# Attention block and routed FFN on one core: bias rows made in the projection stage, first batch's values signalled apart, second batch and weights loaded later

**Profiler page.** How to read it: one execution, slowest core, us unless ns; L and a number is a source line. 1 busy time by engine, 2 the same in 40 slices (tenths; PEclk the granted TensorE clock), 3 DMA queues, 4 the chain that set the end, 5 groups by cost and what they waited for, 6 DMA issues and landing times. The chain is left out here.

```text
span 2191.3 us, 95992 instructions
## 1 busy us (share of the span) xinstructions
PE 2093.7 (96%) x41952; PEld 1003.6 (46%) x41968; DVE 1712.2 (78%) x2219; ACT 1109.0 (51%) x2095; POOL 1028.2 (47%) x1339
## 2 busy tenths in 40 slices
PE   7995999999999999999999999999997499999998
PEld 4562333333333333333333333333333266666665
DVE  5774888888888888888888888888885577777775
ACT  3563555555555555555555555555553244444444
POOL 2332666666666666666666666666662000000000
PEclk9997999999999999999999999999999699999999
DMA  5778121232322323123221232212100422222320
GB/s 156 233 238 175 23 51 24 47 48 39 53 24 48 47 38 54 24 48 47 39 53 24 48 48 41 51 24 48 24 14 15 144 68 82 82 82 78 84 86 32
DMA packets 313227, 141.48 MB, mean 65 GB/s; under 512 B 213764, under 2 KB 298372, under 8 KB 312756
## 3 DMA queue, kind: packets, MB, share of 16 engines
q1 hardware_dynamic: 294676, 118.47, 26.3%
q10 hardware_dynamic: 18208, 17.68, 2.7%
HBM read 91.44 MB, written 44.66 MB: 62 GB/s over the span
## 5 line engine op out<-in xcount | busy, mean ns | idle before, releaser
L780 PE MATMUL s_ps<-e_shift,stat_e 128*32 128x512 f16 x12288 | 848.8, 382 | 3.0 <-POOL stat_e L684 3.0
L746 DVE TENSOR_REDUCE neg_max<-s_ps 128x2 f32<-128x1024 f32 x512 | 627.1, 1225 | 246.7 <-PE s_ps L796 246.2
L680 POOL TENSOR_TENSOR stat_k<-q_rep,mask_b 128x128 f16<-128x128 f16 x1024 | 479.0, 499 | 512.4 <-PE s_ps L796 506.6
L712 ACT ACTIVATE probs<-s_ps,shift 128x512 f32<-128x512 f32 x1024 | 647.5, 683 | 48.6 <-ACT shift L708 1.5
L752 DVE STREAM_TRANSPOSE pt<-probs 128x1024 f32<-128x1024 f32 x513 | 633.2, 1234 | 0.0
L684 POOL TENSOR_TENSOR stat_e<-q_shift,mask_r 128x1024 f16<-128x1024 f16 x256 | 484.8, 1894 | 0.0
L780 PEld LDWEIGHTS s_ps<-e_shift,stat_e 128*32 128x32 f16 x12288 | 281.4, 96 | 438.5 <-issue 201.0
L812 PE MATMUL o_ps<-pt,vq 32*32 32x256 f32 x16992 | 393.9, 388 | 26.1 <-DVE pt L741 22.4
L708 ACT ACTIVATE shift<-neg_max 128x2 f32<-128x2 f32 x512 | 104.2, 204 | 617.0 <-DVE neg_max L746 617.0
L780 PE MATMUL s_ps<-k_rep,stat_k 128*32 128x512 f16 x4096 | 398.4, 379 | 0.0
L1049 POOL TENSOR_TENSOR rstd<-vare,half 128x4 f32<-128x4 f32 x16 | 16.1, 1006 | 427.9 <-DVE vare L1091 427.9
(11 more groups left out here) (156 smaller groups left out, 1853.2 us busy)
## 6 DMA issues: line engine op xcount, KB each, us to landing
k_rep<-qk_scratch SPq DMA_DIRECT2D x62, 256.0 KB, 5.2
qk_scratch<-qk SPq DMA_DIRECT2D x96, 128.0 KB
x_in<-in_x SPq DMA_DIRECT2D x19, 512.0 KB, 6.0
o_scratch<-o_acc SPq DMA_DIRECT2D x68, 128.0 KB, 3.6
v_scratch<-v_sb SPq DMA_DIRECT2D x16, 512.0 KB
vq<-v_scratch SPq DMA_DIRECT2D x64, 128.0 KB, 4.4
inv<-inv_scratch SPq DMA_DIRECT2D x32, 256.0 KB
pv<-o_scratch SPq DMA_DIRECT2D x32, 256.0 KB
```

Source lines behind the costliest of these rows:

```text
L680: last_ = nc.gpsimd.tensor_tensor(stat_k[:, slot, u], q, m, ALU.mult)
L712: nc.scalar.activation(probs[:, pp, u * T:(u + 1) * T], s_ps[:, pp, u], ACT.Exp, bias=shift[:, pp, u:u + 1], scale=SOFT).then_inc(exp_done, 1)
L746: nc.vector.tensor_reduce(neg_max[:, pp], s_ps[:, pp], AX.X, ALU.max, negate=True)\
L780: last_ = nc.tensor.matmul(s_ps[32 * g:32 * g + 32, half, u], stat(g), moving(g), start=start, stop=stop, skip_group_check=True)
```

**Old kernel.**

- time, median of 3: 2197.94 us (2192.51 to 2659.79)
- profiled execution: time / span: 2193.11 / 2191.3 us
- TensorE matmul busy: 2093.7 us (96%)
- VectorE busy: 1712.2 us (78%)
- ScalarE busy: 1109.0 us (51%)
- GpSimd busy: 1028.2 us (47%)
- granted TensorE clock, mean: 0.982

**Task.**

```python
mod = (silu(c) @ wmod).reshape(16, 6, 1, 256)
sa, ca, ga, sb, cb, gb = (mod[:, i] for i in range(6))
ga, gb = (sign(g) * max(abs(g), 0.25) for g in (ga, gb))
h = layernorm(x) * (1 + ca) + sa
x = x + ga * attention(h)            # relative positions; ends with O @ Wo + bo
h = layernorm(x) * (1 + cb) + sb
p = softmax(h @ router_w.T + router_b); mask = top4 blocks of p
r = relu(where(mask, h @ w1.T + b1, 0))
out = x + gb * (r @ w2.T + b2)
```

**Patch.** Tiles `bias_row` and `part` now live through the whole kernel and are filled in the projection stage, by VectorE, ahead of its loop over batches; the two bias copies are issued by SyncE there, behind the `e_shift` copies. In the FFN stage the values and the inverse sums of a batch count on `p_in`, its x and gate on `b_in`. The second batch is loaded after the first half of the weights is split; w1 is issued when the first batch's values are in, w2 when w1 is.

```diff
 # projection stage, SyncE
             for hp in (0, 1):
                 load_positions(sp, scr, keep["e_shift"][hp], hp, keep["e_in"][hp])
+            for n, w in enumerate(("bo", "b2")):
+                sp.dma_start(bias_full[:, n], io[w].rearrange("(a n) -> a n", a=1).to_broadcast([P, D]))\
+                    .then_inc(bias2_in, 16)
             sp.wait_ge(rows_ready, 1)
 # projection stage, VectorE
             low_part(nc.vector, keep["wr_lo"][:, :, :], keep["wr_hi"][:, :, :], wr_full[:, :, :], WS)
+            nc.vector.memset(keep["part"][:, :], 2.0 / P)
+            dve.wait_ge(bias2_in, 32)
+            for n, scale in enumerate((WS, W2S)):
+                nc.vector.tensor_scalar(bias_hi[:, n], bias_full[:, n], scale, None, ALU.mult).then_inc(bias_hi_ready, 1)
+            dve.wait_ge(bias_hi_ready, 2)
+            upper, lower = slice(0, P // 2), slice(P // 2, P)
+            nc.vector.tensor_copy(keep["bias_row"][upper], bias_hi[upper])
+            for n, scale in enumerate((WS, W2S)):
+                low_part(nc.vector, keep["bias_row"][lower, n], bias_hi[lower, n], bias_full[lower, n], scale)
             with dve.Fori(0, B // 2 - 1) as bb:
 # FFN stage
-    NB_IN = 6
+    p_in = [sem("f_p_in0"), sem("f_p_in1")]
+    NP_IN, NB_IN = 4, 2
 ...
 # load_inv and the copies of pv in load: then_inc(b_in[par], 16) becomes then_inc(p_in[par], 16)
 # SyncE
             load(0, 0)
+            load_gates(0, 0)
+            sp.wait_ge(s["whi_ready"], 1)
             load(1, 1)
-            load_gates(0, 0)
             load_gates(1, 1)
 # ScalarE
-            for n, w in enumerate(("bo", "b2")):
-                act.dma_start(bias_full[:, n], ...).then_inc(s["bias_in"], 16)
 ...
+            act.wait_ge(p_in[0], 16 * NP_IN)
+            act.dma_start(w1_full[:, :, :], kp(io["w1T"])).then_inc(s["w_in1"], 16)
             o_high(0, 0)
-            act.dma_start(w1_full[:, :, :], kp(io["w1T"])).then_inc(s["w_in1"], 16)
+            act.wait_ge(s["w_in1"], 16)
             act.dma_start(w2_full[:, :, :], kp(io["w2T"])).then_inc(s["w_in2"], 16)
-            act.wait_ge(s["w_in1"], 16)
             high_weight(w1_hi, w1_full, WS)
 # VectorE, scale_pv
-                dve.wait_ge(b_in[par], 16 * NB_IN * (i + 1))
+                dve.wait_ge(p_in[par], 16 * NP_IN * (i + 1))
 # VectorE, residual_norm
+                dve.wait_ge(b_in[par], 16 * NB_IN * (i + 1))
                 dve.wait_ge(s["wo_ready"], b + 1)
 # VectorE, ahead of scale_pv(0, 0, 0): the memset of part, the wait for bias_in and the six
 # instructions that make bias_row are taken out
 # TensorE, ahead of project_out(0)
-            pe.wait_ge(s["bias_ready"], 6)
```

More of the change, by code:

```diff
@@ L119, in project @@
     e_lo = sb("e_lo", [P, KD, RW], f16)
+    bias_full, bias_hi = sb("bias_full", [P, 2, D], f32), sb("bias_hi", [P, 2, D], f16)
     wo_full, wr_full = sb("wo_full", [P, KD, D], f32), sb("wr_full", [P, KD, NBLK], f32)
@@ L139, in project @@
     wo_in, wohi_ready = sem("wo_in"), sem("wohi_ready")
+    bias2_in, bias_hi_ready = sem("bias2_in"), sem("bias_hi_ready")
     x_loaded = [sem("x_loaded0"), sem("x_loaded1")]
@@ L863, in ffn @@
     gb = sb("gb", [P, 2, D], f32)
[L864 to L867, removed]
+    bias_row, part = keep["bias_row"], keep["part"]
     o_hi, o_lo = sb("o_hi", [P, KD, T], f16), sb("o_lo", [P, KD, T], f16)
@@ L900, in ffn @@
              "lg_ready", "le_in", "le_out", "off_ready", "offt_ps", "offt_ready", "r_ready", "relu_ready",
-             "f_ready", "y_ready", "zeros_set", "passage", "scaled", "summed", "bias_in", "bias_ready")
+             "f_ready", "y_ready", "zeros_set", "passage", "scaled", "summed")
     s = {n: sem("f_" + n) for n in names}
@@ L923, in load_inv @@
                     sp.dma_start(inv[:, par, k], scr["inv"][halves(k), bass.ds(b, 1), :]
-                                 .to_broadcast([H // KD, DH, T])).then_inc(b_in[par], 16)
+                                 .to_broadcast([H // KD, DH, T])).then_inc(p_in[par], 16)
             def load(b, par):
@@ L932, in load @@
                 for k in range(KD):
-                    inc(pv[:, par, k], scr["o"][halves(k), :, one, :].rearrange("h d o i -> h d (o i)"))
+                    sp.dma_start(pv[:, par, k], scr["o"][halves(k), :, one, :].rearrange("h d o i -> h d (o i)"))\
+                        .then_inc(p_in[par], 16)
                 inc(x_in[:, par], x4[one].rearrange("o p t d -> p (o t) d"))
@@ L974, in _ @@
             act.dma_start(spread[0:NBLK, :], io["spread"]).then_inc(s["small_in"], 16)
-            for n, w in enumerate(("bo", "b2")):
-                act.dma_start(bias_full[:, n], io[w].rearrange("(a n) -> a n", a=1).to_broadcast([P, D]))\
-                    .then_inc(s["bias_in"], 16)
             act.sem_inc(y_out[0], 16)
@@ L1169, in _ @@
             dve.wait_ge(s["small_in"], 64)
[L1170 to L1178, removed]
             scale_pv(0, 0, 0)
@@ L1323, in program @@
             "wr_hi": sb("wr_hi", [P, KD, NBLK], f16), "wr_lo": sb("wr_lo", [P, KD, NBLK], f16),
+            "bias_row": sb("bias_row", [P, 2, D], f16), "part": sb("part", [P, P], f16),
             "e_shift": [sb(f"e_shift{i}", [P, 2, EW + 1], f16) for i in (0, 1)],
```

**Forecast.** The prediction took waits on VectorE as the bound: for bias copies before the projection loop (+15 us) and in the chain at the FFN passage (-5 us). Sum +10 us on 2193.11 gave 2204 us, range 2196 to 2212.

**Outcome.** New time over old: 1.0043, so close to no change.

The changed kernel takes 2203.65 us (median of 8, 2202.85 to 2205.33), the kernel before 2194.06 us on the same chip (median of 8 too). The ratio is 1.0043, 95% interval 1.0032 to 1.0055: slower by 9.6 us, clear of noise and within 2%. One execution of the kernel before took 2659.79 us, and the ratio is taken over the others. The profiled execution took 2203.87 us, with a span of 2202.1 us against 2191.3 us.

What follows compares the result with a forecast made beforehand.

Steps and rivals of the forecast that it cites:

- The main cause: Ahead of the projection loop, VectorE waits for two bias copies queued on SyncE behind sixteen `e_shift` issues; net 13 to 17 us lost.
- The length of the wait: Projection stage: VectorE's loop begins at 60.5 to 64.5 us instead of 41.52, 19 to 23 us later.
- What comes back: Projection stage, third round: its 6.1 us wait, from late stores behind SyncE's issues, goes away as VectorE runs later than SyncE.
- The passage: Attention to FFN: with bias rows gone and values signalled apart, `pv` starts sooner, giving back 4 to 6 us.
- less in flight: At the passage, `spread` lands as now or a little earlier, so `pv` can start at about 1707.9 or a little before.
- the held loads: FFN stage: the later second batch and weights still arrive before they are needed, so holding them back costs nothing.
- The sum: Whole kernel: +15 us in the projection stage and -5 at the passage give +10 on 2193.11, so 2204 us.

**Why the prediction came out right, and where its terms did not.**

**The main cause.** The prediction said that the change would be slightly slower, 2204 us, because VectorE would wait ahead of the projection loop for two bias copies queued on SyncE behind sixteen `e_shift` issues. That is what happens. The changed kernel takes 2203.65 us against 2194.06 us; VectorE idles 17.09 us for the copies, and the stage ends 14.7 us later. With nothing else altered than the two copies issued ahead of the position table, the changed kernel takes 2194.37 us, ratio 1.0001 to the kernel before: the wait is the loss. The Trainium skill has the remedy as a rule ("DMA: Bandwidth & Descriptors", Rules for kernel authors): issue a DMA early, compute, and wait on its semaphore late. This case agrees: issued at 19 us, the copies cost no wait, and issued at 53 us they cost 17 us.

**The length of the wait** was expected to put the start of the loop at 60.5 to 64.5 us, with 3 to 7 us for landing and 2.07 us of arithmetic. It starts at 58.96, 1.5 us ahead of that range. The landing was sized rightly: the second copy was used 3.59 us after its issue had ended (53.77 to 57.36; 4.02 us from the issue's start). The arithmetic took 1.60 us (57.36 to 58.96), and the sixteen `e_shift` issues began 1.50 us sooner in this execution (42.47 against 43.97), so that the two issues behind them ended at 53.77 and not at 55.4.

**What comes back** was put at 6.1 us, the long third round of the kernel before. That round did shrink, from 14.58 us to 8.66 us. But the first two rounds grew, from 8.29 and 8.67 us to 9.18 and 10.58 us, and the fourth from 8.26 us to 8.68 us, so that from the start of the first round to the end of the stage only 2.7 us came back (a delay of 17.44 us became 14.74). The step that failed is that the rounds would otherwise take as long as before; the missing term is TensorE's clock. The changed kernel by stretches (start:end, us, busy time and count of each engine, granted clock, DMA share, GB/s):

```profile
44.00:56.00 12.00, 0.00 (x0) 0.00 (x0) 0.00 (x0) 0.58 (x1) 0.00 (x0) 0.60 0.32 82
56.00:64.00 8.00, 0.00 (x0) 0.00 (x0) 5.28 (x19) 0.00 (x0) 3.13 (x2) 0.50 0.05 14
64.00:66.00 2.00, 1.47 (x7) 1.50 (x8) 2.00 (x7) 0.00 (x0) 0.00 (x0) 0.50 0.00 0
66.00:68.00 2.00, 2.00 (x8) 0.83 (x7) 1.27 (x2) 1.34 (x2) 0.00 (x0) 0.50 0.28 73
68.00:70.00 2.00, 2.00 (x6) 0.73 (x5) 1.86 (x5) 1.03 (x3) 1.09 (x1) 0.50 0.64 185
70.00:72.00 2.00, 2.00 (x10) 0.93 (x9) 0.88 (x6) 0.95 (x3) 1.90 (x2) 0.95 0.62 213
```

TensorE is idle in the first two stretches and the clock falls to 0.50, 1.2 GHz (0.60 is the mean of a stretch with both levels). It starts again at that level and has 2.4 GHz back only after 70 us. Its 5.5 us of busy time between 64 and 70 would have been about 2.7 us at the full clock (an estimate, half of it); the first two rounds lost 2.8 us together. The Trainium skill ("TensorE: Matmul & The Clock Gate", What's actually happening) knows just these two levels, the lower as the default that activity releases; these rows agree.

That it is the clock, and not the long wait as such, shows in the kernel in which only the loads and signals of the FFN stage were changed: its projection code is that of the kernel before. In its first round TensorE paused for 2.52 us, as long as in the kernel before, where the clock stayed at 1.00; here it fell:

```profile
46.00:48.00 2.00, 1.76 (x11) 1.28 (x12) 2.00 (x6) 0.51 (x1) 0.00 (x0) 0.85 0.45 110
48.00:50.00 2.00, 2.00 (x6) 0.71 (x5) 2.00 (x5) 1.24 (x3) 0.26 (x1) 0.50 0.42 66
50.00:52.00 2.00, 2.00 (x9) 0.80 (x8) 1.71 (x8) 1.02 (x3) 1.90 (x2) 0.80 0.95 313
```

With 3.4 us of TensorE's work at the lower level, its first two rounds took 18.65 us, 1.7 us more than the 16.96 us of the kernel before. With the bias rows alone moved, 4.1 us of work at that level went with rounds 2.0 us longer, and with the whole change and the copies issued early 3.3 us went with 1.6 us. In all four traces, the changed kernel's included, the loss is about half of the work done at the lower level.

A wait forecast too long (19 to 23 us, 17.44 measured) and a return forecast too large (6.1 us, 2.7 measured) made up for one another: 15 us were forecast for the stage and 14.74 measured. That this term came out so closely is luck.

**The passage** was expected to give back 4 to 6 us, with the step that `pv` could start when the copy of `spread` lands, as early as before or a little earlier with less in flight, its own copies being in by then. That would be at most 7.95 us into the stage (1699.96 to 1707.91). That step failed in both its parts. `spread`, issued at 1714.06, took 7.5 us to land, against 6.3 us in the kernel before, so less in flight didn't make it faster; and the copies of `pv` landed about 0.8 us later still, 7.92 us after their last issue. The product starts 9.77 us into the stage instead of 12.15: 2.4 us sooner, half of what was forecast. With the copies issued early, where the FFN stage is the same, it was 8.28 us, a gain of 3.9 us, so the size varies and stays below the forecast in both traces. The runs show that even this needs both halves of the change. With the loads and signals of the passage changed and the bias rows left in the FFN stage, `pv` started after 12.99 us, still behind the bias rows, and the kernel took 2194.91 us; with the bias rows alone moved it started after 13.67 us, since all six copies of a batch had to land, and the kernel took 2208.12 us. What was forecast of the held loads held: the second batch's `pv` product starts right behind `h_lo` in the changed kernel as before.

**What no term covers.** The attention stage, untouched, took 1.7 us less in the changed kernel's trace (a shift of 14.38 us at its first load, 12.68 us at its last copy, over some 1,500 us). It took 1.8 us less with the bias rows alone moved, 0.7 us less with the copies issued early, and 0.2 us less with the FFN stage's loads and signals alone changed. So it is largest where attention starts latest and doesn't come from the FFN stage, but no run shows why, and the cause stays open.

**The sum.** Forecast were 15 us lost and 5 us given back on 2193.11 us, which makes 2203.1; 2204 was put down. The traces add up to 10.8 us: 14.4 us up to the first load of attention, less 1.7 us in attention and 2.3 us up to the product of `pv`, and 0.4 us more up to the first residual sum. The passage was overrated by more than 2.5 us, and attention, for which no term stood, gave most of that back. The sign and the main cause were foreseen; that the total lies within 1 us of the measurement is in part luck.

**What to carry to other kernels.**

Work moved out of a tight passage into an earlier stage is free only if its inputs are already there: look at where in the issuing queue its copies will stand, and read the end of the row before them, not their own duration. A wait put ahead of a loop on one engine delays every round, and only what was waiting anyway comes back, less what TensorE loses when it starts again at the lower clock. Where several copies gate one start, taking one of them away uncovers the next, so price the gain to the second-latest arrival, and don't count on the others landing sooner for it.

**What the runs showed of the hardware.**

- The queue of SyncE was held by issuing, not by moving bytes: sixteen `e_shift` copies of 35.9 KB took 10.21 us to issue, 0.64 us each, while one landed 2.2 us after its issue (median of the sixteen in the changed kernel; 2.8 us in the kernel before). The Trainium skill ("DMA: Bandwidth & Descriptors", Issuing engines are not separate DMA queues) calls the time to initiate a DMA usually small beside the DMA itself; here one issue is over a quarter of the time to landing, and sixteen in line are several times as long as it.
- A copy of 128 KB that spreads one row over 128 partitions was used 4.02 us after issue in the projection stage of the changed kernel and took 6.0 us to land when issued at 19 us. At the passage the same bias copy took 7.25 us with the loads of two batches issued beside it and 8.38 us with the second batch held back, and the gate copy, of the same shape, 10.65 us with the second batch issued right behind it. So holding the second batch back didn't make the bias copy faster; what sets these times isn't isolated.
- After an idle stretch of 21.4 us TensorE ran at the lower level for the first 5.6 us of work, and the two rounds of the stage in that time were 2.8 us longer than the same rounds at the full clock. A pause of 2.52 us ahead of the same instructions left the clock at 1.00 in one execution and was followed by 0.50 in another, which cost 1.7 us.
